# Image 1 of a fused wavelet and 1x1-convolution kernel: work on pairs of chunks, middle channels loaded first, new engine orders

## The chip, the cores and the metric

The kernel runs on the 8 cores of one Trainium2 chip. Each core takes 2 of the 16 images and nothing is exchanged between cores. The metric is the device time of one execution, of the slowest core, in microseconds (us); lower is better. It was measured three times before the change: 343.09, 343.47 and 344.0, median 343.47 us.

## The reference, cut to what matters

```
x = x + silu(batchnorm(conv0(groupnorm32(x))))      # layer 0
x = x + conv1(groupnorm32(x))                       # layer 1

conv0: channels 0..63: Haar transform, one band per group of 16 channels,
       a 3x3 (1x3, 3x1) depthwise filter on it, inverse Haar transform
       channels 64..255: unchanged
conv1: a 256x256 matrix W = softplus(P)*mask + 1e-3*eye applied to each pixel
```

x is (16, 256, 128, 128) in float32. Group normalization needs sums over a whole image. So each image has two barriers: no silu before the statistics of x are complete, and no product with W before the statistics of the new x are complete.

## The kernel before

**Tiles.** The kernel keeps an image in chunks of 128 partitions x 1024 float32 (512 KB). An image has 8 chunks of part A (channels 0 to 63, upper and lower half of the image side by side), 8 of part D (channels 192 to 255, likewise) and 16 of part C (the 128 middle channels). 45 slots of on-chip memory hold them, so image 1 is loaded into slots as image 0 leaves them.

**Stages of an image.** (1) Loads. (2) Statistics: `bn` on VectorE for each chunk (two `bn_stats`); part D of image 0 is measured with squares on ScalarE (`measure_d`) and sums on TensorE (`sums_d`) instead. `stats` gathers a part, TensorE averages over groups (also called `stats`), `scales` makes scale and shift. The indices of stats and scales are 0 for A, 1 for D, 2 for C. (3) Part A: `vertical` on GpSimd adds or subtracts rows, then `haar` on VectorE does the columns; a `haar` without a `vertical` in the GpSimd order does its own on VectorE (L933). `conv` does nine taps on TensorE (L512), `edges` corrects the borders on VectorE; `keep` copies image 1's result from PSUM to the buffer `u`. (4) Silu on ScalarE into a place (the buffers `silu` or `stage`, or PSUM), then x + silu: by VectorE (`add`), or by GpSimd as an accumulating DMA (`copy`). Then the squares, on ScalarE (`square`, L702) or VectorE (L990). (5) `stats2_ad`, `weights_ad`, `stats2_c`, `weights_c`: second statistics and the matrix scaled with them; `bias_sums` on TensorE and `bias` follow. (6) Products: 32 outputs of 128x1024. `product_t` is the share of A and D (pairs of 64-row matmuls, L543), `product_c` that of C (L551); both together are a `result`. Image 1's products are made of split float32r parts: ScalarE makes a `high` part, VectorE a `low` part. `empty` takes an output from its PSUM bank to a stage buffer, `store` sends it off.

**Two grains.** `GRAIN = (2, 1)`: image 0 does silus, adds and squares on two neighbouring chunks at a time (128x2048), image 1 on single chunks (128x1024).

**Orders.** Every engine's order is written out (`ACT_ORDER`, `DVE_ORDER`, `PE_ORDER`, `POOL_ORDER`, `SP_ORDER`), and each works in order: what waits holds up all that stands behind it. `setup0 0` heads VectorE's order. SP_ORDER holds loads and stores in one queue.

**What a late chunk waits for.** Image 1's first chunks have slots of their own, three wait for the convolutions' scratch memory (`conv_done`), and 19 wait until outputs of image 0 are complete (`mm_done`). In this kernel the 19 are D 7, 6, 5 and all of C. The waits, in order of the list `LATE`, are for 4 outputs (three chunks), then 8, 12, 16 (four chunks each) and 20 (the last four):

```
elif n and (part, q) in LATE:
    sp.wait_ge(mm_done, (LATE.index((part, q)) + MORE_STAGES) // 4 * 4 + 4)
```

PSUM has three banks for outputs (`RING = 3`): output e starts when output e - 3 is emptied. The stage buffers are two for the first four outputs and three after that.

## Time and profile before

| | us |
|---|---|
| median of three runs | 343.47 |
| profiled execution, its own time | 344.45 |
| span of its slowest core | 342.6 |
| spans of all cores | 333.8 to 342.6 |
| TensorE busy | 301.4 (88%) |
| VectorE busy | 264.0 (77%) |
| ScalarE busy | 227.5 (66%) |
| GpSimd busy | 38.9 (11%) |

The span goes from the first to the last instruction of the profiled core; the execution's own time has 1.85 us more around it. Times in the profile count from the start of the span. In the profile PE is TensorE, DVE is VectorE, ACT is ScalarE, POOL is GpSimd and SPq is the queue from which loads and stores are issued.

### The profile page before, as it was taken

What the parts mean: (1) busy time and instruction counts of PE and PEld (TensorE: products, weight loads), DVE (VectorE), ACT (ScalarE), POOL (GpSimd) and SP (SyncE); (2) the same over time, 40 slices, a digit from 0 to 9 for tenths busy, and PEclk for the clock granted to TensorE, in tenths of its full rate; (3) what the DMA queues carried; (4) which work ended last, traced back from release to release, by engine and by line L of the source; (5) the groups of instructions that cost most, each with busy time, mean ns of one, the idle gap of its engine ahead of it and who ended that gap; (6) DMA issues with size and microseconds to landing.
All of it is one profiled execution on the core that took longest, in us unless ns stands there. A gap on an engine that the chain in (4) does not pass through costs nothing.

```text
span 342.6 us, 3618 instructions; the slowest of 8 cores (333.8 to 342.6 us)
## 1 busy us (share of the span) xinstructions
PE 301.4 (88%) x1180; PEld 159.9 (47%) x1180; DVE 264.0 (77%) x503; ACT 227.5 (66%) x300; POOL 38.9 (11%) x44
## 2 busy tenths in 40 slices
PE   0198989639799899799999979999699999999994
PEld 0043434214344444244444323434477787777773
DVE  5798999999988995987679879999744645574640
ACT  4007996967999039629949869999646673634643
POOL 1362002465310000000000000122000000000000
PEclk9999999969989999899999998999899999999998
DMA  7999999982886736668879782989533543535354
GB/s 188 308 335 331 354 310 329 339 257 53 168 168 122 234 135 147 283 176 317 289 277 350 224 331 90 235 248 211 199 123 127 232 194 141 227 126 235 152 228 184
DMA packets 21155, 76.90 MB, mean 224 GB/s; under 512 B 2320, under 2 KB 3344, under 8 KB 20496
## 3 DMA queue, kind: packets, MB, share of 16 engines
q1 hardware_dynamic: 19552, 68.28, 56.4%
q0 software_dynamic: 1584, 8.39, 12.4%
q8 instruction: 9, 0.15, 0.2%
q14 instruction: 10, 0.08, 0.1%
HBM read 34.58 MB, written 33.55 MB: 199 GB/s over the span
## 4 chain that ended last, share of the span: by engine, by line
PE 56%; DVE 20%; DMA 13%; issue 5%; ACT 2%; POOL 1%; SPq 1%; ACTq 0%; DVEq 0%; POOLq 0%
PE mm L551 23%; PE mm L543 22%; DVE bnst L865 7%; DMA xs_all<-in_x 5%; PE mm L512 5%; DMA xs_all<-silu 5%; PE bias_scratch L492 4%; DMA out_x<-stage 3%; DVE xs_all L984 2%; DVE small_values L817 2%; ACT silu L678 2%; DVE xs_all L938 1%; DVE silu L990 1%; SPq L457 1%; PE bias_scratch L534 1%
## 5 line engine op out<-in xcount | busy, mean ns | idle before, releaser
L865 DVE BATCH_NORM_STATS2 bnst<-xs_all 128x6 f32<-128x512 f32 x100 | 62.1, 682 | 7.6 <-DMA xs_all<-in_x 7.5
L512 PE MATMUL mm<-xs_all,lhs 128*128 128x512 f32 x96 | 48.3, 658 | 17.6 <-DVE xs_all L938 17.6
L543 PE MATMUL mm<-xs_all,lhs 64*128 64x512 f32 x256 | 60.4, 612 | 0.8 <-ACT stage L731 0.6
L1085 DVE TENSOR_TENSOR parts<-xs_all,parts 128x1024 fp32r<-128x1024 f32 x32 | 38.4, 1221 | 20.8 <-ACT parts L723 20.6
L731 ACT ACTIVATE stage<-mm,small_values 128x1024 f32<-128x1024 f32 x26 | 28.8, 1108 | 32.7 <-PE mm L551 24.5
L702 ACT ACTIVATE junk<-xs_all 128x1024 fp8e4<-128x1024 f32 (+1 forms) x37 | 49.1, 1326 | 1.9 <-DVE xs_all L984 0.7
L543 PE MATMUL mm<-parts 64*128 64x512 f32 x384 | 48.8, 405 | 0.2 <-ACT xs_all L731 0.2
L551 PE MATMUL mm<-parts 128*128 128x512 f32 x192 | 46.5, 396 | 0.0
L723 ACT ACTIVATE parts<-xs_all 128x1024 fp32r<-128x1024 f32 x32 | 32.8, 1052 | 20.3 <-PE mm L551 13.9
L543 PEld LDWEIGHTS mm<-parts 64*128 64x128 f32 x384 | 36.9, 190 | 11.3 <-issue 2.1
L543 PEld LDWEIGHTS mm<-xs_all,lhs 64*128 64x128 f32 x256 | 24.0, 192 | 35.4 <-issue 33.0
L551 PEld LDWEIGHTS mm<-parts 128*128 128x128 f32 x192 | 35.3, 188 | 10.3 <-issue 2.5
L512 PEld LDWEIGHTS mm<-xs_all,lhs 128*128 128x128 f32 x96 | 19.7, 211 | 41.9 <-issue 41.9
L551 PE MATMUL mm<-xs_all,lhs 128*128 128x512 f32 x80 | 36.8, 610 | 2.1 <-DVE stage L1106 2.1
L1106 DVE TENSOR_SCALAR stage<-mm,small_values 128x1024 f32<-128x1024 f32 x18 | 23.1, 1283 | 18.4 <-PE mm L543 8.8
L678 ACT ACTIVATE silu<-xs_all,small_values 128x1024 f32<-128x1024 f32 (+1 forms) x26 | 33.7, 1296 | 3.5 <-DVE small_values L920 1.1
L731 ACT ACTIVATE xs_all<-mm,small_values 128x1024 f32<-128x1024 f32 x16 | 17.7, 1109 | 21.3 <-PE mm L551 13.7
L984 DVE TENSOR_TENSOR xs_all<-xs_all,silu 128x1024 f32<-128x1024 f32 (+1 forms) x19 | 24.0, 1277 | 3.7 <-ACT silu L678 3.7
L551 PEld LDWEIGHTS mm<-xs_all,lhs 128*128 128x128 f32 x80 | 14.6, 190 | 21.7 <-issue 18.8
L551 PE MATMUL mm<-last_c,lhs 128*128 128x512 f32 x48 | 24.4, 644 | 0.0
L512 PE MATMUL mm<-xs_all,u 128*128 128x512 f32 x48 | 21.9, 592 | 0.0
L694 ACT ACTIVATE junk<-xs_all 128x1024 fp8e4<-128x1024 f32 x8 | 8.4, 1056 | 19.9 <-DMA xs_all<-in_x 19.4
(129 smaller groups left out, 296.8 us busy)
## 6 DMA issues: line engine op xcount, KB each, us to landing
xs_all<-in_x SPq DMA_DIRECT2D x58, 512.0 KB, 13.0
out_x<-stage SPq DMA_DIRECT2D x44, 512.0 KB, 3.1
out_x<-xs_all SPq DMA_DIRECT2D x20, 512.0 KB, 2.8
last_c<-in_x SPq DMA_DIRECT2D x6, 512.0 KB, 19.5
xs_all<-stage POOLq DMA_DIRECT2D x3, 1024.0 KB, 7.0
xs_all<-silu POOLq DMA_DIRECT2D x6, 512.0 KB, 5.2
xs_all<-silu POOLq DMA_DIRECT2D x1, 1024.0 KB, 7.0
last_c<-silu POOLq DMA_DIRECT2D x1, 1024.0 KB, 7.0
```

Of the source, the lines that this page charges most:

```text
L492: last = pe.matmul(sums_bank(part), grp_half, chunk_of(part, 0, q)[:, h * HALF:(h + 1) * HALF], start=(of[0][2], 0) == (q, h), stop=(of[-1 ...
L512: last = pe.matmul(conv_bank(pb), tap_matrix(tap), cpad[:, pb * BROWS + dy:pb * BROWS + dy + BROWS, dx:dx + QW], start=tap == 0, stop=tap ...
L543: last = pe.matmul(buffer[:, a * HALF:(a + 1) * HALF], lhs_of[lanes, 1 + i, m * P:(m + 1) * P], chunk[lanes, :], start=first and i == 0, s ...
L551: last = pe.matmul(buffer[:, a * HALF:(a + 1) * HALF], lhs_of[:, 0, m * P:(m + 1) * P], chunk, start=first, stop=last_of_unit)
L678: act.activation(silu_unit(name, n, q), tile_of(part, n, q), ACT.Silu, scale=pas_s[:, n, part:part + 1], bias=pas_b[:, n, part:part + 1], ...
L702: act.activation(junk[:, 0:GRAIN[n] * CHUNK], x1, ACT.Square, saturate=False, accum_out=squares[:, n, column:column + 1]).then_inc(squared ...
L723: act.activation(in_two(high_tile(j)), halves(LAST, j)[0], ACT.Identity).then_inc(high_ready, 1)
L731: act.activation(stage_buffer(at), mm[at % RING][:, :], ACT.Identity, bias=bias[:, n, e % 2:e % 2 + 1]).then_inc(emptied_act, 1)
L865: last = dve.bn_stats(bnst[:, row + h, :], chunk_of(part, n, q)[:, h * HALF:(h + 1) * HALF])
L984: dve.tensor_tensor(x1, x1, silu_unit(name, n, k), ALU.add).then_inc(added_dve, 1)
L1085: dve.tensor_tensor(in_two(low_tile(j)), halves(LAST, j)[0], in_two(high_tile(j)), ALU.subtract) \
L1106: dve.tensor_scalar(stage_buffer(at), mm[at % RING][:, :], bias[:, n, e % 2:e % 2 + 1], None, ALU.add) \
```

## The change

- `GRAIN = (2, 2)`: image 1's silus, adds and squares take two chunks each. A pairs are neighbours; D pairs are (0,4), (5,6), (1,7), (2,3), whose slots lie apart, so the operand is a strided view of two slots.
- A silu of image 1 now has two places instead of three: place 0 (two thirds of the `silu` buffer) for A and D, and place 0 or `u` for C once all of A is through. So the silus of A, and those of D, follow one another through one place: each waits for the add or copy of the one before.
- Image 1's middle channels C are loaded before D. The chunks with slots of their own or waiting for `conv_done` are C 0 to 4; C 5 to 15 and then D 0, 4, 5, 6, 1, 7, 2, 3 are the 19 late ones. D's `bn` results go to the unused end of the `silu` buffer.
- `lhs_ready` becomes two semaphores, so that C's weights can come before those of A and D; the second half of `weights_c` waits for `bias_mm` of image 0, and `split_weights` for the last silus in `u`.
- `setup` is split in two, the second half behind the first `haar`s. A function `warm` is defined and not used by the new order.
- All five orders are new. Image 0 has 2 verticals on GpSimd instead of 6, image 1 has 6 instead of 7.

```
-GRAIN = (2, 1)
+GRAIN = (2, 2)
-EARLY_D = HAAR_SLOT - SPARE - POS
-AFTER_CONV = EARLY_D + SLOTS - HAAR_SLOT
+EARLY_C = HAAR_SLOT - SPARE - POS
+AFTER_CONV = EARLY_C + SLOTS - HAAR_SLOT
+LATE_D = (0, 4, 5, 6, 1, 7, 2, 3)
+D_PAIRS = ((0, 4), (5, 6), (1, 7), (2, 3))
...
-    late = [(D, q) for q in reversed(range(AFTER_CONV, POS))] + [(C, k) for k in range(PLACES)]
+    late = [(C, q) for q in range(AFTER_CONV, PLACES)] + [(D, q) for q in LATE_D]
...
 ACT_ORDER, before and after
-    measure_d0 6, exponentials0 0, measure_d0 1, silu_a0 0 1, measure_d0 2 7 3 4 0 5, square_a0 0 1, silu_d0 0 2
-    1 3, silu_a0 2, square_d0 1 2, silu_a0 3, square_d0 0, silu_c0 0 3 1, square_d0 3, silu_c0 4, square_a0 2 3,
-    silu_c0 5 6, square_c0 0, silu_c0 2, square_c0 3, silu_c0 7, square_c0 1 5 2, empty0 0 1 2 3, silu_a1 0 1 2
...
+    measure_d0 2, exponentials0 0, silu_a0 0, measure_d0 3 7 4 5 0 1, square_a0 0, measure_d0 6, silu_a0 1,
+    silu_d0 0 1 2, square_d0 1, square_a0 1, square_d0 0, silu_d0 3, square_d0 2, silu_a0 2 3, square_d0 3,
+    silu_c0 0 2 7 3, square_a0 2 3, silu_c0 5, square_c0 2, silu_c0 6, square_c0 3, silu_c0 1, square_c0 0,
+    silu_c0 4, square_c0 7 5 1, empty0 0 1 2 3, silu_a1 0, empty0 4, silu_a1 1, empty0 6, silu_a1 2 3, empty0 8
+    10 11, square_a1 2, empty0 12, square_a1 0, empty0 14, square_a1 1, empty0 15, silu_c1 0 7, square_c1 0,
+    silu_c1 2, square_c1 7, silu_c1 3 4, empty0 19, square_c1 2, silu_c1 5, empty0 20, square_c1 4, silu_c1 1,
+    square_c1 3, empty0 22, silu_d1 0, silu_c1 6, silu_d1 2, square_c1 1, silu_d1 3, square_c1 5, silu_d1 1,
+    empty0 27, square_d1 0, high1 0, square_d1 2, empty0 28, square_d1 3, high1 1 2, empty0 29 30, high1 3,
+    empty0 31, empty1 0, high1 4, empty1 1, high1 5 6 7, empty1 3 4, high1 8 9, empty1 5, high1 10, empty1 6,
...
 DVE_ORDER, before and after
-    setup0 0, haar0 0, bn_a0 2, haar0 1 2, bn_a0 3, haar0 3, raw_weights0 0, bn_a0 0 6 1, haar0 4, bn_a0 7 5 4,
-    haar0 5, stats0 0, scales0 0, haar0 6, edges0 0, bn_c0 2 3 4, edges0 1, haar0 7, bn_c0 13, made_weights0 0,
...
-    square_c0 4, add_c0 6, weights_ad0 0, square_c0 6, add_c0 7, square_c0 7, keep1 2, stats2_c0 0, keep1 3,
...
+    setup0 0, bn_a0 1, haar0 0 1, setup0 1, bn_a0 7 4 3, haar0 2 3, bn_a0 5 6, raw_weights0 0, bn_a0 0 2, stats0
+    0, haar0 4, scales0 0, edges0 0, haar0 5, bn_c0 1 11 10, haar0 6, add_a0 0, made_weights0 0, bn_c0 15,
+    edges0 1, haar0 7, bn_c0 12 4, stats0 1, bn_c0 14, scales0 1, bn_c0 2, add_a0 1, bn_c0 7 13, add_d0 1,
+    edges0 2, haar1 0, bn_c0 6, add_d0 0, bn_c0 0, add_d0 2, edges0 3, bn_c0 3, haar1 1, bn_c0 8 9 5, stats0 2,
+    haar1 2, scales0 2, add_a0 3 2, add_c0 0, haar1 3 4, add_c0 7, bn_a1 5, haar1 5, stats2_ad0 0, keep1 0,
+    haar1 6, bn_a1 0, keep1 1, bn_a1 1, haar1 7, add_c0 6, square_c0 6, keep1 2, weights_ad0 0, add_c0 4,
+    square_c0 4, stats2_c0 0, keep1 3, weights_c0 0, bn_a1 7, bias0 0, bn_a1 4 2 6 3, stats1 0, scales1 0,
+    edges1 0, bn_c1 0, edges1 1 2 3, bn_c1 1, add_a1 0, empty0 5, add_a1 1, empty0 7, add_a1 2, bn_c1 5 7 6 3 4,
+    empty0 9, add_a1 3, bn_c1 2, square_a1 3, bn_c1 11 8 9 10 14 13 12, empty0 13, bn_c1 15, stats1 2, scales1
+    2, empty0 16, bn_d1 6, add_c1 0, bn_d1 4, empty0 17, add_c1 7 2, empty0 18, bn_d1 0, add_c1 3 4, bn_d1 5 1 3
+    7 2, stats1 1, empty0 21, scales1 1, add_c1 1, add_d1 0, empty0 23 24, add_d1 2, empty0 25, add_d1 3,
+    square_c1 6, stats2_c1 0, empty0 26, weights_c1 0, low1 0, square_d1 1, stats2_ad1 0, low1 1, weights_ad1 0,
+    low1 2, bias1 0, low1 3 4 5, empty1 2, low1 6 7 8 9 10, empty1 7, low1 11, empty1 9, low1 12 13, empty1 10,
...
 PE_ORDER, after
+    sums_d0 7 2, conv0 0, stats0 0, conv0 1, sums_d0 0 5 6 1 4 3, stats0 1, conv0 2 3, stats0 2, conv1 0 1 2,
+    stats2_ad0 0, conv1 3, product_t0 0, stats2_c0 0, product_t0 1 2, bias_sums0 0, product_c0 0 1 2, result0 3,
+    stats1 0, product_t0 4 5, product_c0 4 6 5 7, product_t0 6 7 8 9 10, product_c0 8 9 10 11, product_t0 12 11
+    13, product_c0 14 12 13 15, product_t0 14 15 16, stats1 2, product_c0 16, product_t0 17, product_c0 17 18,
+    product_t0 18, result0 19, product_c0 20, product_t0 20, result0 21, product_c0 22, product_t0 22 23,
+    product_c0 23, stats1 1, product_c0 24 25, product_t0 24 25, product_c0 26, product_t0 26 27, product_c0 27
+    28, product_t0 28, stats2_c1 0, product_t0 29 30, product_c0 29 30 31, stats2_ad1 0, product_c1 0 1,
+    product_t0 31, product_t1 0, bias_sums1 0, product_t1 1 2 3 4, product_c1 2 3 4, result1 5, product_t1 6 7,
...
-    vertical0 0 2 4 5 6 7, vertical1 0, copy_d0 3, vertical1 1 2 3 4 5, copy_c0 3 4, vertical1 6, copy_c0 5 2,
-    copy_c1 7 2 6 12 3 11
+    vertical0 1 7, vertical1 0 1, copy_d0 3, vertical1 3 4, copy_c0 2, vertical1 6, copy_c0 3 5, vertical1 7,
+    copy_c0 1, copy_c1 5 6, copy_d1 1
...
 SP_ORDER, before and after
-    load_a0 0 3 1 2, weights0 2, load_a0 6, weights0 0, load_a0 4 5, load_d0 2, load_a0 7, load_d0 1 6, load_c0
...
+    load_a0 4, weights0 0, load_a0 1 3 0, load_d0 2 7, load_a0 7 5 2 6, load_c0 13 1, weights0 2, load_d0 3 6 0,
...
+    load_c0 5, load_a1 4 5 7, load_c0 3 8, load_a1 6 3, swap0 0, load_a1 2, load_c1 2 0, store0 0 1, load_c1 1,
+    store0 2, load_c1 7 5 4, store0 3 4, load_c1 3 6, store0 5, load_c1 10 9, store0 6 7, load_c1 8, store0 8 9,
+    load_c1 11, store0 10, load_c1 14 13 12 15, store0 11 12 13, load_d1 6 5 4, store0 14 15, load_d1 0, store0
+    16 17, load_d1 3 2 1 7, store0 18 19 20 21 22 23 24 25 26 27 28 29 30 31, store1 0 1 2 3 4 5 6 7 8 9 10 11
...
-    places, last_use = {}, {"psum": -3, 0: -2, 1: -1}
+    places, last_use = {}, {"psum": -3, 0: -2, 1: -1, "u": -1}
...
-            places[step] = [t for t in SILUS if t[1] == LAST].index(step) % SILU_UNITS
-            continue
-        allowed = ("psum", 0, 1) if added_by_dve(step) else (0, 1)
+            late = step[0] == "silu_c" and all(t in places for t in SILUS if t[:2] == ("silu_a", LAST))
+            allowed = (0, "u") if late else (0,)
+        else:
+            allowed = ("psum", 0, 1) if added_by_dve(step) else (0, 1)
...
+        def two_slots(one, two):
+
+            one, two = ((slot if slot < SLOT_C[0][KEPT_FROM] else slot - (PLACES - KEPT_FROM)) for slot in (one, two))
+            slots = xs_all[:, 0:own_slots * CHUNK + (SLOTS - HAAR_SLOT) * CHUNK].rearrange("p (s w) -> p s w", w=CHUNK)
+            low_slot, high_slot = min(one, two), max(one, two)
+            return slots[:, low_slot:high_slot + 1:high_slot - low_slot, :]
```

## Rows read from the trace of the kernel before

**Rows 1.** The shortest core: span, granted TensorE clock.

```profile
core 4: 333.8 us, clock 0.985
```

**Rows 2.** Windows: busy us of PE, PEld, DVE, ACT, POOL; then clock, DMA.

```profile
118.60:203.40 84.80, 80.56 (x268) 33.49 (x267) 70.12 (x131) 58.34 (x93) 0.00 (x0) 0.98 0.75 255
119.80:250.40 130.60, 122.63 (x418) 52.05 (x418) 111.04 (x226) 97.92 (x154) 5.19 (x6) 0.96 0.72 231
250.40:338.40 88.00, 87.94 (x542) 67.86 (x541) 45.62 (x39) 49.95 (x50) 0.00 (x0) 1.00 0.44 177
```

**Rows 3.** Waits of TensorE, 119.8 to 250.5 us: total, times, longest.

```profile
PE scratch L528 <- DVE small_values L1014: 3.0, 1, 3.0
PE scratch L518 <- DVE small_values L878: 2.2, 1, 2.2
PE mm L551 <- DVE stage L1106: 2.1, 1, 2.1
```

**Rows 4.** The chain that ended last: start, duration, what.

```profile
114.68 0.08 DVE small_values L1007
...
119.78 6.97 PE mm L551 x16
...
130.16 9.76 DMA out_x<-stage
...
190.61 8.87 DMA xs_all<-in_x
```

**Rows 5.** Timeline of TensorE: start, duration, operation, count, idle time before.

```profile
15.67 7.37 PE L512 MATMUL mm<-xs_all,lhs 128*128 128x512 f32 x12 [15.67 <-DVE xs_all L938]
...
178.95 7.14 PE L543 MATMUL mm<-xs_all,lhs 64*128 64x512 f32 x32
...
191.57 1.98 PE L551 MATMUL mm<-last_c,lhs 128*128 128x512 f32 x4
...
203.63 3.42 PE L551 MATMUL mm<-last_c,lhs 128*128 128x512 f32 x4
```

**Rows 6.** Timeline of VectorE, up to 78 us.

```profile
11.94 1.29 DVE L865 BATCH_NORM_STATS2 bnst<-xs_all 128x6 f32<-128x512 f32 x2 [1.62 <-DMA xs_all<-in_x]
13.14 1.51 DVE L933 SCALAR_TENSOR_TENSOR silu<-xs_all,cn 128x512 f32<-128x512 f32 x1
...
16.68 0.74 DVE L933 SCALAR_TENSOR_TENSOR silu<-xs_all,cn 128x512 f32<-128x512 f32 x1
...
27.84 0.36 DVE L878 SCALAR_TENSOR_TENSOR small_values<-small_values 128x1 f32<-128x1 f32 x1
...
31.00 0.21 DVE L920 SCALAR_TENSOR_TENSOR small_values<-small_values 128x1 f32<-128x1 f32 x1
...
73.59 0.22 DVE L878 SCALAR_TENSOR_TENSOR small_values<-small_values 128x1 f32<-128x1 f32 x1
...
77.68 0.21 DVE L920 SCALAR_TENSOR_TENSOR small_values<-small_values 128x1 f32<-128x1 f32 x1
```

**Rows 7.** Landing times of the loads issued at 1.18 and 7.99 us.

```profile
xs_all<-in_x SPq DMA_DIRECT2D x1, 512.0 KB, 6.1
...
xs_all<-in_x SPq DMA_DIRECT2D x1, 512.0 KB, 15.1
```

**Rows 8.** Groups by shape: busy us, mean ns of one, idle before.

```profile
L678 ACT ACTIVATE silu<-xs_all,small_values 128x1024 f32<-128x1024 f32 x24 | 29.5, 1230 | 3.1 <-DVE small_values L920 1.1 <-DMA xs_all<-silu 1.0 <-DVE xs_all L984 0.8
...
L702 ACT ACTIVATE junk<-xs_all 128x2048 fp8e4<-128x2048 f32 x12 | 22.8, 1904 | 0.8 <-DVE xs_all L984 0.4
...
L984 DVE TENSOR_TENSOR xs_all<-xs_all,silu 128x1024 f32<-128x1024 f32 x18 | 21.7, 1221 | 3.7 <-ACT silu L678 3.7
...
L678 ACT ACTIVATE silu<-xs_all,small_values 128x2048 f32<-128x2048 f32 x2 | 4.2, 2088 | 0.4 <-DVE xs_all L978 0.4
...
L984 DVE TENSOR_TENSOR xs_all<-xs_all,silu 128x2048 f32<-128x2048 f32 x1 | 2.3, 2280 | 0.0
```

**Rows 9.** Issues of accumulating DMAs on GpSimd: count, KB each, us to landing.

```profile
xs_all<-silu POOLq DMA_DIRECT2D x1, 1024.0 KB, 7.0
```

More of the change, by code:

```diff
@@ L188, in shares @@
 def shares(one, other):
-    def units(step):
-        place = PLACE_OF[step]
-        return {place} if step[1] == LAST else {0: {0, 1}, 1: {"stage"}, "psum": {"psum"}}[place]
-    return bool(units(one) & units(other))
+    return PLACE_OF[one] == PLACE_OF[other]
 def through(order, *step):
@@ L450, in load @@
                 first = (0, POS, 2 * POS)[part]
-                if n and part == D and EARLY_D <= q < AFTER_CONV:
+                if n and part == C and EARLY_C <= q < AFTER_CONV:
                     sp.wait_ge(conv_done, IMAGES * PAIRS)
@@ L567, in split_products @@
                 return last
+            weights_seen = set()
             def wait_bank(n, e):
@@ L582, in product_t @@
                     wait_bank(n, e)
-                if e == 0:
-                    pe.wait_ge(lhs_ready, 2 * n + 1)
+                if ("ad", n) not in weights_seen:
+                    pe.wait_ge(lhs_ad_ready, n + 1)
+                    weights_seen.add(("ad", n))
                 if n == LAST:
@@ L593, in product_c @@
                     wait_bank(n, e)
-                if e == 0:
-                    pe.wait_ge(lhs_ready, 2 * n + 2)
+                if ("c", n) not in weights_seen:
+                    pe.wait_ge(lhs_c_ready, n + 1)
+                    weights_seen.add(("c", n))
                 if n == LAST:
@@ L857, in made_weights, with bn_rows @@
                 last.then_inc(weights_made, 1)
-            bn_at = (0, 2 * POS, 0)
+            def bn_rows(part, n):
+                if n and part == D:
+                    return bnst_d
+                return bnst[:, 2 * POS:, :] if part == D else bnst
             def bn(part, n, q):
-                row = bn_at[part] + 2 * BNS["adc"[part], n].index(("bn_" + "adc"[part], n, q))
+                row = 2 * BNS["adc"[part], n].index(("bn_" + "adc"[part], n, q))
+                to = bn_rows(part, n)
                 dve.wait_ge(x_in[n][part][q], 16)
                 for h in range(2):
-                    last = dve.bn_stats(bnst[:, row + h, :], chunk_of(part, n, q)[:, h * HALF:(h + 1) * HALF])
+                    last = dve.bn_stats(to[:, row + h, :], chunk_of(part, n, q)[:, h * HALF:(h + 1) * HALF])
                 last.then_inc(dve_step, 1)
@@ L874, in stats @@
                 if chunks:
-                    of = bnst[:, bn_at[part]:bn_at[part] + 2 * chunks, :]
+                    of = bn_rows(part, n)[:, 0:2 * chunks, :]
                     dve.wait_ge(dve_step, steps[0])
```

122 lines of the change are left out of this document (54 added, 68 removed).

## The prediction, made before the result was known

> **What bounds the kernel now.** I read the cores first, then busy time by windows, then TensorE's waits, then the timelines of TensorE and VectorE. The profiled core is the slowest at 342.6 us; the shortest has 333.8 [rows 1], so stalls differ by core. From 250.4 us on TensorE is busy 87.94 of 88.0 us at full clock [rows 2]: 61 half products of image 1 at 1.44 us each, which the change leaves alone. After them come about 4 us of last output and store. So two stretches can move: from 119.8 us (first C product of image 0) to 250.4 us, and all that is ahead of 119.8 us.
>
> In the middle stretch TensorE has 61 half products of image 0. Four in a row take 7.14 us, of which 0.07 overlaps the next record: 1.77 each; one between two of the other kind takes 1.98, so 0.15 more per switch [rows 5]. The sum is 61 x 1.77 + 27 switches x 0.15 + three halves of image 1 x 1.44 + 2.3 for bias and statistics = 118.6 us. The stretch took 130.6 [rows 2]. The loss of 12 us is 7.3 us of three waits [rows 3] and nearly 5 us of short waits and low clock. The waits are: an output bank whose emptying waited for a store that took 9.76 us behind three loads [rows 4]; the statistics of C, after last loads that landed 8.87 us after issue [rows 4]; and C's second statistics.
>
> Ahead of 119.8 us the two barriers of image 0 set the pace: C's statistics end at 73.8 and its scales at 77.9 [rows 6], the C products begin at 119.8 [rows 4].
>
> **The change, part by part.**
>
> *Coarser work in image 1.* A silu of two chunks takes 2.09 us against 2 x 1.23, an add 2.28 against 2 x 1.22 [rows 8]. Of D and C 24 silus become 12: 12 x 0.37 = 4.4 us less on ScalarE, with the reading of sums some 6.5; adds save 13 x 0.16 = 2 us on VectorE. A silu on a strided pair of slots has no row; between one contiguous 2.09 and two singles at 2.46, I take 2.09, the nearest in shape; the four D silus on the path make at most 1.5 us of difference. None of this is TensorE work, so by itself it is worth only what it takes from waits.
>
> *Fewer verticals on GpSimd ahead of the first barrier.* Image 0 has two on GpSimd instead of six, so VectorE does four more: 4 x 0.74 = 3.0 us [rows 6]. Also A's chunk 0 is now fifth in the load queue. Landings: 1.18 + 6.1 = 7.3 us for the first and 7.99 + 15.1 = 23.1 for the eighth chunk [rows 7], or 1.75 us per 512 KB when the weights between are counted. Chunk 1 then lands at about 9.9, chunk 0 at 13.3, and VectorE idles some 5.5 us up to then instead of the 1.6 [rows 6]. One more vertical (0.74) and two haars fewer (-1.0) stand ahead of A's statistics: they end at 28.2 + 3.9 - 0.3 = 31.8. The first conv, which began at 15.7 [rows 5], waits for haars 0 to 2, now behind three `bn` and one vertical, at 24.2; with 8.3 us at full clock and up to 1.9 for low clock it holds TensorE until 33.5, and A's scales come at about 36.5 instead of 31.1 [rows 6]: +5.4. VectorE is then in work without a pause until C's statistics, as before (73.8 - 31.1 = 42.7); haar 5 and two verticals have moved into this stretch (+2.0), so they end at 81.2. One haar of image 1 with its own vertical stands ahead of the scales: they end at 85.6, 7.7 later.
>
> From there ScalarE has 8 silus and 8 squares of two chunks, 8 x 2.09 + 8 x 1.90 = 31.9 by rows 8, some 34.2 with reading the sums. The last square is done at 119.8; C's statistics, weights and bias then take 119.78 - 114.68 = 5.1 [rows 4]. C products start at about 125.0, against 119.8: +5.2 (one VectorE square fewer at the end gives 2.5 of the 7.7 back). Bounds: +3, if early landings are quicker; +8, if nothing is given back.
>
> At this place the Trainium skill (SBUF — State Buffer, "SBUF: two separate sides") says that a GpSimd operation and a VectorE one with two inputs in SBUF lock each other out of a shared port pair. The row of 1.51 us for the first own vertical against 0.74 for the next [rows 6] agrees: GpSimd was in a vertical then. By that rule fewer verticals there would make VectorE's own work quicker. I give this its case below.
>
> *The store stall.* The three loads that wait for 4 outputs now stand behind store 2 and ahead of store 3. Output 3 is done five halves after 125.0, at 134, store 3 lands some 10 us later, at 145; output 5 needs that buffer and its bank is wanted at 148. The wait of 2.1 us goes, with the low clock after it (some 1.9).
>
> *C before D.* All C loads are through by 12 outputs, so C's statistics, silus and most squares lie under TensorE's work. The last four loads are now D's and still wait for 20 outputs, 37 halves after 125.0, at about 191; with 8.9 to 9.5 us they land at 200.5. VectorE then is the tight one: between C's weights and D's statistics it has 21 + 8 `bn` of 1.2 us, 9 adds and a square of 2.28, 7 empties of 1.28, three statistics and two scales: about 75 us, where it had 70.1 of 84.8 [rows 2]. With its waits for silus (one place, so silu and add of A alternate) it ends D's statistics at about 206. TensorE gets there after 45 halves and 17 switches: 125.0 + 79.5 + 3 = 207.5. No wait, with 1.5 us to spare. The 2.2 us wait goes.
>
> *The end of image 0.* D's scales are ready at 210.2. Then four silus and three adds alternate through place 0: 4 x 2.09 + 3 x 2.28 = 15.2, with reads of sums and hand-overs 16.8, so 227. The last addition is a DMA of 1 MB, 7.0 us [rows 9] plus 0.9 to issue: 235. Square 2.3, statistics 1.1: 238; a `low` part 1.2: the first C product of image 1 at 239.2. TensorE has finished output 30 and C's half of 31 at 236.8, two waits for banks of 0.8 us included. So a wait of 2.4 us stands where 3.0 stood. The weights of A and D take nearly as long as C's (5.1 with the bias, [rows 4]), I take 4.6 us, from 239.2; TensorE fills that with two halves (2.9) and the last A-D half (1.9), then one half of image 1 and the bias: the point that lay at 250.4 comes at 247, and with a little low clock after the wait 247.5.
>
> *The sum.* 247.5 + 88.0 + 4.2 = 339.7 for the span, 2.9 less than before. The first stretch loses 5.2, the middle one gains 8.1. The profiled execution took 344.45, 1.85 more than its span, and stands 1.0 above the median; less 2.9 the median is 340.5. `setup` in two halves, the added semaphores and the wait for image 0's `bias_mm` cost nothing: the first is in the walk, the last has long been met.
>
> The 1.98 us group after the 2.2 us wait took 3.42 [rows 5], so a wait of this length costs nearly twice itself. The Trainium skill (TensorE: Matmul & The Clock Gate, "What's actually happening") says the clock falls to 1.2 GHz when the array was idle and comes back only after sustained work; by it, short waits of 0.8 us would cost no more than themselves, as I have counted them.
>
> **The rivals.**
>
> *The early stretch is not longer (A).* If VectorE's own operations gain from GpSimd's absence, or the first conv is not what A's scales wait for, C products start at 120 as before. For it: TensorE had slack there. Against it: 3 us of verticals and 4 us of idle are plain in the queue. The time is 340.5 - 5.2 = 335.3. Chance 0.20.
>
> *The store stall comes back (B).* Three loads still stand ahead of store 3, and cores differ by 9 us [rows 1], so on the slowest core one wait of 2 us with its low clock may stay: 340.5 + 3.9 = 344.4, or 343.5 where it overlaps D's wait. Chance 0.14.
>
> *VectorE's queue becomes the bound (C), the one on the slow side.* D's `bn`, statistics and scales stand behind empties and adds in one queue with 7 us of air in 82. If they end over 4.5 us later than I say (late D loads, ten hand-overs from ScalarE of 0.5), TensorE waits: the 1.5 us of slack are used, each further microsecond moves the alternating chain and the end one for one, and a wait of over 2 us adds 1.7 of low clock. At a slip of 6 us: 340.5 + 4.5 + 1.7 = 346.7. For it: the queue is fuller than before. Against it: the air. Chance 0.26.
>
> **How the numbers follow.** The forecast, 338.5 to 342.4, has 0.40. A measurement of this kernel can tell about 0.3% (1 us) from no change, so the border of faster is 342.4 and of slower 344.5. Faster: forecast 0.38 + A 0.19 = 0.57. Within: 0.15, mostly B. Slower: C 0.25 and a part of B = 0.28. The range of 8 in 10 takes in A and most of C: 334 to 347.5; the bounds of the early shift alone (+3 to +8) give 338.3 to 343.3.
>
> **What the profile after will show.** First conv at about 24 us instead of 15.7; C's statistics of image 0 at about 81; first C product of image 0 at 125. In TensorE's waits no store wait near 140, a small one at D's statistics near 207, one of 2 to 3 us at the second statistics near 237. The stretch of image 1's last 61 halves again 88 us. The prediction is wrong if that first C product comes before 122 or after 128, or if TensorE waits over 3 us at D's statistics.

## The result, and the profile after

The changed kernel takes 344.53 us (median of 20 runs), against 343.16 us of the kernel before in 20 runs beside it. The ratio is 1.0048, with a 95% interval of 1.0026 to 1.0069, so it is slower by half a per cent. I had forecast 340.5 and a gain of 0.9%. A repeat (`after_again`, below) gave 1.0021 [0.9998, 1.0044], an interval that just includes no change.

The slowest core of the profiled execution has a span of 342.0 us, where it had 342.6; the shortest has 336.9 [rows 1: 333.8].

```profile
core 1: 336.9 us, clock 0.978
...
core 4: 342.0 us, clock 0.975
```

One core of one execution misleads here, since cores of one profile differ by up to 9 us. So the table has, over the eight cores of each profile, the mean of the start of the same TensorE instruction (us from the start of the span; "end of image 0" is the end of image 1's `bias_sums`, the point that lay at 250.4 on the core that I had read):

| mean of 8 cores | before, two profiles | after, two profiles |
|---|---|---|
| A's statistics, image 0 | 27.9, 27.8 | 31.0, 30.6 |
| C's statistics, image 0 | 73.4, 73.4 | 76.7, 76.4 |
| first C product, image 0 | 118.1, 117.5 | 120.1, 119.9 |
| D's statistics, image 1 | (another order) | 205.7, 204.3 |
| second statistics of A and D, image 1 | (another order) | 239.1, 237.4 |
| end of image 0 | 246.6, 245.8 | 247.9, 246.3 |
| first C product to end of image 0 | 128.4, 128.4 | 127.8, 126.4 |
| all waits of TensorE in that stretch | 7.2, 7.6 | 7.5, 6.1 |

The early stretch is longer by some 2.2 us (forecast 5.2), the middle one shorter by 0.6 to 2.0 (forecast 8.1), the last one the same. Two profiles of one and the same kernel differ by up to 1.6 us at the end of image 0, so a milestone of a single profile below shows nothing finer than that. Windows of core 4 after, for [rows 2]; columns are busy us of PE, PEld, DVE, ACT and POOL, then clock, DMA share, GB/s:

```profile
120.20:207.70 87.50, 83.01 (x271) 32.84 (x270) 72.83 (x119) 55.14 (x58) 0.85 (x1) 1.00 0.84 260
120.20:250.00 129.80, 121.14 (x410) 50.13 (x409) 106.81 (x199) 87.52 (x90) 2.97 (x3) 0.99 0.79 239
250.00:338.00 88.00, 87.47 (x553) 67.49 (x552) 56.26 (x48) 42.16 (x42) 0.00 (x0) 1.00 0.46 185
```

The last 88 us are full as before (TensorE busy 87.5). In the middle, ScalarE is busy 87.5 us instead of 97.9 and VectorE 106.8 instead of 111.0, as the coarser work should give, and TensorE loses 8.7 us in 129.8 all the same. Its waits there (total, times, longest), for [rows 3]:

```profile
PE mm L571 <- DVE stage L1142: 2.4, 1, 2.4
PE mm L563 <- DVE stage L1142: 1.9, 2, 1.6
PE mm L571 <- ACT stage L754: 1.1, 1, 1.1
PE mm L563 <- DVE xs_all L1142: 1.0, 1, 1.0
PE mm L571 <- DVE xs_all L1142: 0.8, 1, 0.8
PE mm L571 <- DVE parts L1118: 0.6, 1, 0.6
PE scratch L538 <- DVE small_values L908: 0.5, 1, 0.5
```

L1142 and L754 are the emptyings of output banks. The three large waits of before are gone, and in their place stand smaller ones, nearly all for a bank. Behind what did its emptying stand in its engine's order? At 155.45 behind a silu of A; at 158.44 and 176.19 behind runs of `bn`, which are no coarser than before (in the second one, `bn`s waited 1.6 us for loads); at 218.85 behind the add of D's first silu, which itself was late. Where they lie, from the timeline of TensorE (in brackets the idle time before the group), for [rows 5]:

```profile
155.45 1.98 PE L571 MATMUL mm<-xs_all,lhs 128*128 128x512 f32 x4 [1.07 <-ACT stage L754]
158.44 5.42 PE L563 MATMUL mm<-xs_all,lhs 64*128 64x512 f32 x24 [1.00 <-DVE xs_all L1142]
176.19 1.99 PE L563 MATMUL mm<-xs_all,lhs 64*128 64x512 f32 x8 [1.64 <-DVE stage L1142]
...
218.85 2.73 PE L571 MATMUL mm<-last_c,lhs 128*128 128x512 f32 x4 [2.41 <-DVE stage L1142]
221.51 4.60 PE L563 MATMUL mm<-xs_all,lhs 64*128 64x512 f32 x16
...
242.00 3.00 PE L571 MATMUL mm<-parts 128*128 128x512 f32 x12 [0.63 <-DVE parts L1118]
```

The groups behind the wait of 2.41 us took 2.73 and 4.60 us instead of 1.98 and 3.70 (granted clock 0.71 from 218.8 to 221.5, 0.79 from there to 226); those behind the waits of 1.00 to 1.64 took their usual time. Statistics are waited for by 0.5 us at most on this core: D's ran on VectorE until 207.5 and TensorE came to them at 207.7.

The store wait did not vanish either. It went to VectorE. The store of output 3 left late behind three loads and took longer (the chain; for [rows 4]), and VectorE, which empties output 5 into the same stage buffer, stood still (its timeline):

```profile
130.70 11.48 DMA out_x<-stage
...
203.27 9.73 DMA xs_all<-silu
...
217.78 10.29 DMA xs_all<-u
```
```profile
142.27 1.28 DVE L1142 TENSOR_SCALAR stage<-mm,small_values 128x1024 f32<-128x1024 f32 x1 [4.03 <-DMA out_x<-stage]
148.95 2.29 DVE L1008 SCALAR_TENSOR_TENSOR xs_all<-silu,xs_all 128x2048 f32<-128x2048 f32 x1 [1.99 <-ACT silu L691]
```

The last two rows of the chain are additions by DMA of 1 MB: 9.7 and 10.3 us, where [rows 9] had 7.0. The first of them holds place 0, through which all silus of D go. ScalarE's timeline shows that chain of D:

```profile
213.08 2.09 ACT L700 ACTIVATE silu<-xs_all,small_values 128x2048 f32<-128x2048 f32 x1 [2.32 <-DMA xs_all<-silu]
...
217.63 2.09 ACT L700 ACTIVATE silu<-xs_all,small_values 128x2048 f32<-128x2048 f32 x1 [0.28 <-DVE xs_all L1014]
...
226.76 2.09 ACT L700 ACTIVATE silu<-xs_all,small_values 128x2048 f32<-128x2048 f32 x1 [0.47 <-DVE xs_all L1014]
```

The early stretch, VectorE first and then TensorE, for [rows 6, 5]:

```profile
10.87 1.29 DVE L895 BATCH_NORM_STATS2 bnst<-xs_all 128x6 f32<-128x512 f32 x2 [4.42 <-DMA xs_all<-in_x]
13.44 0.75 DVE L963 SCALAR_TENSOR_TENSOR xs_all<-xs_all,cn 128x512 f32<-128x512 f32 x1 [1.28 <-DMA xs_all<-in_x]
...
18.23 3.66 DVE L895 BATCH_NORM_STATS2 bnst<-xs_all 128x6 f32<-128x512 f32 x6 [1.50 <-DMA xs_all<-in_x]
...
26.54 0.67 DVE L872 SCALAR_TENSOR_TENSOR u<-stage 128x512 f32<-128x512 f32 x1
...
30.25 0.22 DVE L908 SCALAR_TENSOR_TENSOR small_values<-small_values 128x1 f32<-128x1 f32 x1
...
32.46 0.22 DVE L840 SCALAR_TENSOR_TENSOR small_values<-small_values 128x1 f32<-128x1 f32 x1
```
```profile
16.57 6.35 PE L512 MATMUL bias_scratch<-xs_all,cn 128*128 128x512 f32 x8 [16.57 <-DMA xs_all<-in_x]
23.12 5.42 PE L532 MATMUL mm<-xs_all,lhs 128*128 128x512 f32 x12 [0.20 <-DVE xs_all L968]
28.38 2.74 PE L532 MATMUL mm<-xs_all,u 128*128 128x512 f32 x6
```

The first convolution begins at 23.1 instead of 15.7 and ends at 31; A's statistics stand behind it on TensorE. Up to C's statistics VectorE waits 7.0 us for loads of x where it waited 1.8, and is busy for 70.5 us instead of 71.3 (means of the cores): the loads are what lengthens this stretch, not work.

### The profile page after: what moved, and what is told of

The parts are those of the page before. It is cut to its first block, busy times and chain, and to the rows that moved or that the text cites. A ratio compares the mean times of both kernels' runs of the same rounds, so it can differ in the third digit from the quotient of the medians.

```text
span 342.0 us, 3508 instructions; the slowest of 8 cores (336.9 to 342.0 us)
## 1 busy us (share of the span) xinstructions
PE 299.4 (88%) x1180; PEld 157.6 (46%) x1180; DVE 267.2 (78%) x489; ACT 211.0 (62%) x230; POOL 23.8 (7%) x31
## 4 chain that ended last, share of the span: by engine, by line
DVE 32%; PE 32%; DMA 19%; issue 7%; ACT 5%; SPq 2%; POOL 2%; DVEq 0%; ACTq 0%; POOLq 0%
PE mm L563 16%; PE mm L571 15%; DVE bnst L895 10%; DMA xs_all<-in_x 7%; DMA out_x<-stage 6%; DVE xs_all L1014 3%; DMA xs_all<-u 3%; DMA xs_all<-silu 3%; DVE xs_all L1008 3%; SPq L471 2%; DVE xs_all L968 2%; DVE stage L1142 1%; DVE small_values L840 1%; DVE silu L1020 1%; DVE small_values L843 1%
## 5 line engine op out<-in xcount | busy, mean ns | idle before, releaser
L895 DVE BATCH_NORM_STATS2 bnst<-xs_all 128x6 f32<-128x512 f32 x84 | 52.2, 679 | 8.2 <-DMA xs_all<-in_x 8.1
L1118 DVE TENSOR_TENSOR parts<-xs_all,parts 128x1024 fp32r<-128x1024 f32 x32 | 38.3, 1220 | 15.8 <-ACT parts L746 15.8
L725 ACT ACTIVATE junk<-xs_all 128x2048 fp8e4<-128x2048 f32 x25 | 47.5, 1902 | 4.5 <-DVE xs_all L1014 3.4
L754 ACT ACTIVATE stage<-mm,small_values 128x1024 f32<-128x1024 f32 x24 | 26.5, 1106 | 33.7 <-PE mm L571 15.4
L532 PE MATMUL mm<-xs_all,lhs 128*128 128x512 f32 x96 | 45.7, 628 | 1.6 <-DVE xs_all L968 1.6
L563 PE MATMUL mm<-parts 64*128 64x512 f32 x384 | 46.7, 394 | 0.1
L1142 DVE TENSOR_SCALAR stage<-mm,small_values 128x1024 f32<-128x1024 f32 x20 | 25.6, 1280 | 18.7 <-PE mm L571 9.5
L571 PE MATMUL mm<-xs_all,lhs 128*128 128x512 f32 x80 | 36.4, 602 | 1.1 <-ACT stage L754 1.1
L512 PE MATMUL bias_scratch<-xs_all,cn 128*128 128x512 f32 x32 | 16.8, 687 | 16.6 <-DMA xs_all<-in_x 16.6
L700 ACT ACTIVATE silu<-xs_all,small_values 128x2048 f32<-128x2048 f32 x10 | 20.9, 2087 | 3.6 <-DMA xs_all<-silu 2.3
L512 PEld LDWEIGHTS bias_scratch<-xs_all,cn 128*128 128x128 f32 x32 | 7.0, 223 | 25.4 <-issue 25.4
L1014 DVE TENSOR_TENSOR xs_all<-xs_all,silu 128x2048 f32<-128x2048 f32 x7 | 16.0, 2283 | 3.0 <-ACT silu L700 3.0
## 6 DMA issues: line engine op xcount, KB each, us to landing
xs_all<-u POOLq DMA_DIRECT2D x1, 1024.0 KB, 10.3
```

Source lines behind the costliest of these rows:

```text
L512: last = pe.matmul(sums_bank(part), grp_half, chunk_of(part, 0, q)[:, h * HALF:(h + 1) * HALF], start=(of[0][2], 0) == (q, h), stop=(of[-1 ...
L532: last = pe.matmul(conv_bank(pb), tap_matrix(tap), cpad[:, pb * BROWS + dy:pb * BROWS + dy + BROWS, dx:dx + QW], start=tap == 0, stop=tap ...
L563: last = pe.matmul(buffer[:, a * HALF:(a + 1) * HALF], lhs_of[lanes, 1 + i, m * P:(m + 1) * P], chunk[lanes, :], start=first and i == 0, s ...
L571: last = pe.matmul(buffer[:, a * HALF:(a + 1) * HALF], lhs_of[:, 0, m * P:(m + 1) * P], chunk, start=first, stop=last_of_unit)
L700: act.activation(unit_of(name, n, q), tile_of(part, n, q), ACT.Silu, scale=pas_s[:, n, part:part + 1], bias=pas_b[:, n, part:part + 1], ac ...
L725: act.activation(to, x1, ACT.Square, saturate=False, accum_out=squares[:, n, column:column + 1]).then_inc(squared_act, 1)
```

## The experiments

Where more than one run was taken, the ratio is to runs of the kernel before on the same chip. The changed kernel itself has 1.0021 to 1.0048 on that scale.

**The changed kernel once more.** No edit.

> The changed kernel once more, unchanged, as the base of the runs beside it. In the two profiles at hand the mean over the eight cores of the start of the first C product of image 0 is 118.1 us before and 120.1 after, and of the end of image 1's bias sums 246.6 before and 247.9 after. If the loss is real and sits there, this run has again 120.0 (within 0.5) and 247.9 (within 1), and a time of 1.003 to 1.007 of the kernel before. If the difference of the two profiles was chance, these means move by over 1 us.

Measured: 1.0021 [0.9998, 1.0044], first C product at 119.9, end of image 0 at 246.3. The time is just under the 1.003 that I had set. The early loss was seen again. The end of image 0 moved by 1.6 us, more than I had allowed, so the loss at that point was in part chance. The time was above 1 twice, once clear of it.

**The early orders of before.** Everything ahead of image 0's C products from the orders of before, everything behind from the new ones:

```
 ACT/DVE/PE/POOL/SP_ORDER
-    (changed, up to image 0's last C squares, conv1 and bias0)
+    (the kernel before's)
```

> The changed kernel with the orders of the kernel before for all that is ahead of image 0's C products (loads, verticals, haars, statistics, silus of image 0), and the new orders behind it. Theory 1, the loss is the early orders and what is won there reaches the end: mean start of the first C product back from 120.1 to 118.1, end of image 1's bias sums from 247.9 to about 246, time 0.994 of the changed kernel, 0.999 of the one before. Rival, the middle stretch is bound by something that does not start with the C products (D's late loads, copies, the alternating chain through place 0): start at 118.1 but the bias sums stay at 247 to 248 and the time within 0.2% of the changed kernel.

Measured: 0.9962 [0.9940, 0.9984]; the first C product comes at 117.7 instead of 120.1 (mean of the cores), A's statistics at 27.9. Against the changed kernel (1.0021 beside it) that is 0.6%, as theory 1 said: the early orders cost the whole loss, and the new orders behind them are worth 0.4% by themselves. The end of image 0 stands at 246.5 in this profile, no sooner than in the second profile of the changed kernel; the gain shows in the times of 12 runs, not in this one profile, which is of the slowest of them.

**Image 0's verticals back on GpSimd.**

```
-vertical0 1 7, vertical1 0 1, ...
+vertical0 1 0 4 5 6 7, vertical1 0 1, ...
```

> The changed kernel with one edit: image 0's verticals 0, 4, 5, 6 and 7 are back on GpSimd, so VectorE's queue up to C's first statistics is shorter by five operations of 0.74 us, 3.7 us. Theory 1 (VectorE's own verticals are what lengthens the stretch up to the first C product): C's statistics of image 0 come at about 73.5 instead of 76.7 (mean of the cores), the first C product at 117.5 to 118.5 instead of 120.1, and the ratio to the kernel before falls from 1.003 to 0.996 to 0.999. Rival (GpSimd and VectorE hinder each other, or the order of the loads decides): what the verticals save, slower haars, bn and additions take back; the first C product stays within 0.5 us of 120.1 and the ratio stays 1.002 to 1.005.

Measured: 1.0103 [1.0067, 1.0139]; C's statistics at 77.5, the first C product at 121.4, 0.8 us beyond the bound of my rival. Vertical 7 was on GpSimd already, so VectorE's queue lost four operations of 0.74 us and not the five that I counted, and got longer. Its timeline says why (core 4):

```profile
15.04 0.49 DVE L968 SCALAR_TENSOR_TENSOR xs_all<-xs_all,cn 128x256 f32<-128x256 f32 x1 [4.30 <-POOL xs_all L794]
...
26.22 1.52 DVE L872 SCALAR_TENSOR_TENSOR u<-stage 128x512 f32<-128x512 f32 x1
...
32.37 1.28 DVE L840 SCALAR_TENSOR_TENSOR small_values<-small_values 128x1 f32<-128x1 f32 x1
```

The same instructions took 0.67 (L872) and 0.22 us (L840) in the kernel above. GpSimd's timeline for the same moments:

```profile
25.92 1.27 POOL L794 TENSOR_TENSOR silu<-silu,xs_all 128x512 f32<-128x512 f32 x1
...
32.37 1.26 POOL L794 TENSOR_TENSOR xs_all<-xs_all 128x512 f32<-128x512 f32 x1
```

VectorE's L840 began with the addition at 32.37 and ended with it at 33.65; L872 began 0.3 us into the other one and could do its own work only behind it. So 0.85 and 1.06 us were lost in the two meetings, more than the 0.74 of an own vertical each. Up to C's statistics the mean of the cores is: 3.0 us of own verticals saved, 2.2 more in L840, L872 and the haars (L968), and 1.5 more of waits (4.5 for GpSimd's verticals came, some 4 for loads went). `bn_stats` kept its 0.68 us throughout. GpSimd's vertical 0 comes 0.8 us later than VectorE's own did. The Trainium skill (SBUF — State Buffer, "SBUF: two separate sides") says that a VectorE operation with two inputs in SBUF and a GpSimd one that reads SBUF lock each other out for a whole instruction. L872 and L840 have two inputs, `bn_stats` has one; the trace agrees. By it a vertical on GpSimd is not free for VectorE.

**The load queue.** Two single runs (345.6 and 346.9 us), for their milestones. First A's chunk 0 ahead, then also all of A ahead of D's chunks 2 and 7 and the first convolution ahead of their sums:

```
-load_a0 4, weights0 0, load_a0 1 3 0, load_d0 2 7, load_a0 7 5 2 6, ...
+load_a0 0, weights0 0, load_a0 1 3 4, load_d0 2 7, load_a0 7 5 2 6, ...   (chunk0_first)
+load_a0 0, weights0 0, load_a0 1 3 4 7 5 2 6, load_d0 2 7, ...            (a_before_d)
-sums_d0 7 2, conv0 0, stats0 0      +conv0 0, stats0 0, sums_d0 7 2       (a_before_d)
```

> The changed kernel with A's chunk 0 first in the load queue and chunk 4 in its place. My term for this: VectorE's wait of 1.3 us ahead of the first haar goes and A's first statistics (31.0 us on TensorE, mean of the cores) come 1.3 us sooner, 29.7; C's statistics too. Rival: VectorE then waits 1.3 us longer for chunk 7, which is seventh in the queue behind two chunks of D; A's statistics stay at 31.0 within 0.3, C's at 76.7.

> As chunk0_first, and D's chunks 2 and 7 are loaded behind all of A; their sums follow the first convolution and its statistics on TensorE. If the loads set A's statistics: VectorE's waits of 1.3 and 1.5 us go, the first convolution begins at about 20.5 instead of 23.1 and A's statistics come at 28.5 to 29. If the first convolution runs in part at the low clock because nothing ran on TensorE before it (my term of up to 1.9 us), it takes 9 to 10 us instead of 7.8 and A's statistics come at 30 to 30.5. Rival: VectorE's queue sets them, 31.0. In the first case C's statistics and the first C product come 2 us sooner too, 74.7 and 118.1.

Measured: with chunk 0 first A's statistics stay at 30.9 and C's at 76.6; the wait moved to the next late chunk (VectorE's timeline):

```profile
10.14 1.29 DVE L895 BATCH_NORM_STATS2 bnst<-xs_all 128x6 f32<-128x512 f32 x2 [3.42 <-DMA xs_all<-in_x]
18.64 3.66 DVE L895 BATCH_NORM_STATS2 bnst<-xs_all 128x6 f32<-128x512 f32 x6 [3.29 <-DMA xs_all<-in_x]
```

With A ahead of D the first convolution starts 3.4 us sooner (on core 4), takes 2.9 us longer, and A's statistics come at 30.5; D's then come 2 us late, and with them C's (78.8) and the first C product (122.2) (TensorE and VectorE):

```profile
19.70 8.29 PE L531 MATMUL mm<-xs_all,lhs 128*128 128x512 f32 x12 [19.70 <-DVE xs_all L967]
```
```profile
30.72 0.29 DVE L935 TENSOR_SCALAR small_values<-scratch 128x1 f32<-128x1 f32 x1 [2.53 <-PE scratch L537]
52.35 0.16 DVE L917 TENSOR_REDUCE small_values<-squares 128x1 f32<-128x8 f32 x1 [2.79 <-PE bias_scratch L511]
```

The same 12 matmuls took 5.42 us where sums had run ahead of them and 8.29 us as TensorE's first work. So three things stand within 3 us of each other at that place: VectorE's queue, the loads, and the convolution. Neither of these two edits gave anything.

**Store 3 ahead of the three loads.**

```
-store0 2, load_c1 7 5 4, store0 3 4
+store0 2 3, load_c1 7 5 4, store0 4
```

> The changed kernel with store 3 of image 0 ahead of the three loads of C that wait for 4 outputs. In the trace VectorE idles 4.0 us at 138 us, for the buffer of that store. Theory, VectorE's queue bounds the middle stretch: that idle goes, the adds of A come 3 to 4 us sooner, and image 1's bias sums end 1.5 to 3 us sooner (245 to 246.5), time 0.992 to 0.996 of the changed kernel. Rival, the queue catches up because later waits (C's loads that need 12 outputs, the copies) stand at fixed points of TensorE's progress: the idle goes, but the bias sums end within 0.7 us of 247.9 and the time is the same.

Measured: 1.0004 [0.9984, 1.0023], 0.2 to 0.4% below the changed kernel, inside the scatter of its two measurements. The end of image 0 stands at 246.3, as in the second profile of the changed kernel. So little of the stall reached the end, as the rival said. VectorE's wait of 4.03 us is 0.28, and waits for A's silus take part of it (its timeline):

```profile
139.10 1.28 DVE L1142 TENSOR_SCALAR stage<-mm,small_values 128x1024 f32<-128x1024 f32 x1 [0.28 <-PE mm L571]
141.99 2.29 DVE L1008 SCALAR_TENSOR_TENSOR xs_all<-silu,xs_all 128x2048 f32<-128x2048 f32 x1 [1.60 <-ACT silu L691]
...
147.47 2.29 DVE L1008 SCALAR_TENSOR_TENSOR xs_all<-silu,xs_all 128x2048 f32<-128x2048 f32 x1 [1.72 <-ACT silu L691]
```

A's silus (3.1 us) and adds (2.3 us) alternate through place 0, so they set their own pace.

**Bank emptyings ahead of coarse work.**

```
-silu_a1 2 3, empty0 8          +silu_a1 2, empty0 8, silu_a1 3
-bn_c1 6 3 4, empty0 9          +bn_c1 6, empty0 9, bn_c1 3 4
-bn_c1 14 13 12, empty0 13      +bn_c1 14 13, empty0 13, bn_c1 12
-add_c1 1, add_d1 0, empty0 23  +add_c1 1, empty0 23, add_d1 0
```

> The changed kernel with four emptyings of banks moved ahead of coarse work that they stood behind: output 9 ahead of two bn of VectorE, output 8 ahead of a silu of A on ScalarE, output 13 ahead of one bn, output 23 ahead of the first addition of D. Theory (the short waits of TensorE for banks are what the middle stretch loses): these waits, 1.0, 1.0, 1.6 and 2.4 us with low clock after the last, shrink by 3 to 4 us in sum, and the ratio to the kernel before falls from 1.003 to 0.992 to 0.995. Rival (the chain of D's silus and additions through one place sets the end of the stretch): TensorE gets through its products sooner, but waits as much longer for the second statistics; the second statistics of A and D stay within 0.5 us of 238.5 (mean of the cores), TensorE's sum of waits stays near 7, and the ratio stays 1.001 to 1.005.

Measured: 0.9996 [0.9971, 1.0021], between theory and rival. The four waits shrank as the theory said, from 3.8 and 3.4 us in the two profiles of the changed kernel to 0.4 (means of the cores). But TensorE's waits for statistics grew from 1.6 and 1.0 us to 4.0, so that all its waits together are 6.9, between 7.5 and 6.1. These waits stand at C's first and second statistics (TensorE, core 7):

```profile
176.47 0.38 PE L537 MATMUL scratch<-small_values,cn 128*128 128x2 f32 x2 [1.70 <-DVE small_values L907]
...
227.50 0.38 PE L547 MATMUL scratch<-small_values,cn 128*128 128x2 f32 x2 [2.38 <-DVE small_values L1043]
```

VectorE makes the statistics in the same queue: TensorE now reached them before VectorE did. The second statistics of A and D came at 238.8, within my rival's bound, but what held TensorE was mostly C's statistics and not D's chain.

**C's pair 6 sooner.** Silu of C 6 ahead of D's first and kept in `u`, the add of C 1 ahead of D's scales.

> The changed kernel with image 1's silu of C pair 6 ahead of the first silu of D on ScalarE, which waits there 2.3 us for the copy of C pair 5, and the addition of C pair 1 ahead of D's scales on VectorE, so that pair 6 finds its place free. Its copy, which took 10.3 us, then ends 4 to 5 us sooner. Theory, the copies' landings (9.7 and 10.3 us instead of the 7.0 that I took) set the end of the middle stretch: VectorE's wait of 1.4 us at 226.7 goes, C's second statistics come 1.5 to 2.5 us sooner, bias sums at 246 to 246.5, time 0.995. Rival, the chain silu, add, silu, add of D through one place sets it: C's statistics come sooner but the bias sums stay within 0.5 us.

Measured: 1.0035 [1.0016, 1.0055]. No gain: the copy ended some 10 us sooner (issued at 208.9 instead of 216.9 on core 0, 8.0 us instead of 10.3), but C's second statistics came at 230.0 instead of 228.5 and 227.4, against both expectations. On the profiled core D's scales were done 6.0 us after D's statistics instead of 3.8, by the add put ahead of them.

**The DMA that holds place 0.** First the silu of C's pair 5 ahead of emptying and square, then behind both emptyings:

```
-empty0 19, square_c1 2, silu_c1 5, empty0 20, square_c1 4
+silu_c1 5, empty0 19, square_c1 2, empty0 20, square_c1 4   (copy5_sooner)
+empty0 19, silu_c1 5, empty0 20, square_c1 2 4              (copy5_behind_empty)
```

> The changed kernel with one edit: the silu of C's pair 5, which is added by a DMA out of place 0, goes ahead of a square and of an emptying on ScalarE. Theory (the silus of D go one by one through place 0, and the first of them waits 2.3 us for this DMA to land; this chain sets the second statistics): the DMA lands 2 to 3 us sooner, D's first silu starts at about 211 instead of 213.1, the second statistics of A and D come 2 us sooner (237 instead of 239.1), and the ratio to the kernel before falls from 1.003 to 0.997. Rival (ScalarE and VectorE are both full from there to the second statistics, so the waits only move): ratio within 0.0015 of the changed kernel's.

> The changed kernel with the silu of C's pair 5 ahead of the square of pair 2, as in copy5_sooner, but with both emptyings kept ahead: empty 19, silu, empty 20, then the square. If copy5_sooner gave nothing because its silu held up empty 19 and so the product behind it (TensorE waited 0.9 to 1.9 us for that bank, and D's statistics came 1.4 us later), then here D's statistics stay at 205.7, the wait of D's first silu of 2.3 us is 0 to 0.5, the second statistics of A and D come at 237 to 237.5, and the ratio is 0.997 to 1.000. If D's chain has other slack: ratio 1.002 to 1.005, as the changed kernel's.

Measured: 1.0065 [1.0037, 1.0093] and 1.0027 [1.0005, 1.0050]. In the first the wait of D's first silu is gone, but the emptying held up by the silu is paid by TensorE (its timeline, core 0), and D's statistics come at 207.1 instead of 205.7:

```profile
200.88 1.98 PE L570 MATMUL mm<-last_c,lhs 128*128 128x512 f32 x4 [1.12 <-ACT stage L753]
```

In the second D's statistics stay at 205.6, but the DMA took 10.8 us on core 0 and D's silu still waited 1.25 there (0.27 on core 5). The second statistics came at 238.6, between the 239.1 and 237.4 of the changed kernel. So the 2 us of the theory are not there, and a smaller gain on the changed kernel is not shown.

**Squares to ScalarE.** `square_c1 6` and `square_d1 1` moved from VectorE to ScalarE.

> The changed kernel with the last square of C and one of D moved from VectorE to ScalarE, 4.6 us less in VectorE's queue at the end of image 0. Theory (VectorE's queue is what the second statistics wait for): they come 1 to 2 us sooner, at 236.5 to 237.5, and the ratio falls by 0.003 to 0.006. Rival (the chain of D's silus, additions and last copying DMA sets it): ratio unchanged within 0.002, or 0.5 to 1 us longer because ScalarE now has the two squares behind the last silu.

Measured: 1.0132 [1.0096, 1.0168], 0.8 to 1.1% above the changed kernel, or about 3 to 4 us where the rival had at most 1. ScalarE does the last square of D at the very end (its timeline, core 4):

```profile
224.72 2.09 ACT L699 ACTIVATE silu<-xs_all,small_values 128x2048 f32<-128x2048 f32 x1 [0.47 <-DVE xs_all L1013]
...
237.71 1.91 ACT L724 ACTIVATE junk<-xs_all 128x2048 fp8e4<-128x2048 f32 x1
```

From the end of D's last silu to the end of the last square it is 12.8 us, against 10.6 in the changed kernel (the last on VectorE, 228.8 to 239.4). That is 2.2 us of the loss; ScalarE has no air there.

**Together.** The early orders of before, the four emptyings and store 3; then with each of the two edits for pair 5.

> The orders of the kernel before up to the C products of image 0, the changed ones behind them, with the four emptyings moved as in the kernel of the banks and store 3 ahead of the three loads. If the early loss and the bank waits add up: early alone gave 0.996, with 2 us more of the middle 0.990. If the chain of D sets the end of the middle stretch whatever the banks do: 0.994 to 0.997, as the early orders alone gave. VectorE should show no wait over 1 us at 138.

> The same edit in the kernel that has the early orders of before, four emptyings sooner and store 3 first. There the first silu of D waited 2.3 us for the DMA, but D's scales were only 0.6 us older than it. So 0.5 us sooner by the theory, 0.989 instead of 0.991; by the rival no change.

> The same edit in the kernel with the early orders of before, four emptyings sooner and store 3 first. There D's first silu can gain only about 0.6 us. First theory: 0.986 to 0.989 against 0.991 and 0.987 of the two earlier forms; rival: 0.990 to 0.992.

Measured: 0.9908 [0.9877, 0.9939], 0.9872 [0.9835, 0.9908], 0.9855 [0.9830, 0.9880]. The last is 338.3 us, the fastest: 1.4% under the kernel before. The first is near my sum of the early loss and the bank waits (0.990), the others lie on the side of the theory. VectorE still waits 1.6 us near 138, for a silu of A. Against `early` (0.9962) the emptyings and store 3 give 0.5%, and 1.1% with pair 5 as well. Alone, on the changed kernel, emptyings, store 3 and pair 5 gave some 0.4, 0.3 and 0.1%. What pair 5 adds here (0.5%) is less sure: the intervals of the first and the last just overlap, and one profile each doesn't show it (end of image 0 at 243.1, 243.3 and 242.8).

**The kernel before, a second profile.**

> The kernel before, unchanged, for a second profile of its middle stretch. If the 12 us of loss that I read between the first C product of image 0 and the last 61 halves were in part the profiled core's own: mean of the cores 126 to 129 us for that stretch (first profile 128.5), against 130.6 of the core that I read. Rival: 130 to 131 on the mean too.

Measured: 128.4 us on the mean of the cores, as in the first. The core that I had read was 2.2 us above that.

## Why the prediction was wrong, by its own steps

The time lay inside my range, but it went the other way. The sum was to be +5.2 - 8.1; on the mean of the cores it was about +2.2 - 1.3. That the time is off by 4 us and not by 7 is luck: the loss was overestimated by 3.0 and the gain by 6.8.

*Early stretch, +5.2: mis-sized, measured about +2.2.* The first C product came at 120.2, ahead of the 122 that I had named as the sign of being wrong, and C's statistics at 76.7 instead of 81. The first convolution at 24.2 was nearly right (23.1), and so was the reason, A's late chunks. Two terms were wrong. The "up to 1.9 for low clock" was 0, since D's sums ran on TensorE just ahead (5.42 us for the 12 matmuls; 8.29 without such work). And the +2.0 for a haar and verticals up to C's statistics did not show: from A's to C's statistics it is 45.7 us after and 45.5 before. `vert` shows why: what VectorE pays for its own verticals (3.0 us for four) it saves in operations that GpSimd no longer holds up (2.2) and in waits (1.5). That was my rival A for this part; for the whole stretch it was wrong, as `early` shows.

*Store stall, 2.1 + 1.9 gone: right for the profiled core, too large for the others.* Output 3's store landed at 142.2 instead of 145, after the emptying of output 5 wanted it at 138.2. I asked when the bank is wanted, not what stands behind the emptying on VectorE. TensorE did not wait there, and by `store3_first` VectorE's stall cost 0.2 to 0.4%, no more than the scatter. But in the kernel before, this wait was 1.0 us on the mean of the cores, half of what I took to be won.

*C before D, no wait at D's statistics: right in the clock (207.5 and 207.7 against 206 and 207.5), wrong in the sum. This is the step that failed.* I let TensorE go from the first C product through 45 halves and 17 switches in 82.5 us without one wait for a bank. It took 87.5 on the profiled core (120.2 to 207.7): 4.0 us of waits for emptyings, 0.5 for C's statistics and 0.5 of rest. On the mean of the cores it took 85.6 and 84.4 in the two profiles. The times agree only because the early stretch was overestimated by as much. What an emptying stands behind in its own queue was nowhere in my sum: I had priced coarse work by what it saves. `banks` shows that these waits go when the emptyings are put ahead, and that most of them come back at statistics which VectorE then has later: TensorE's banks and its statistics hang on the same full queue. Coarse silus account for 1.3 of the 4.0 us, runs of `bn` of the old size for 2.6. No run had the new orders with the fine grain, so how much of this is the grain and how much the order stays open.

*The end of image 0.* D's scales at 210.2 were nearly right (211.1). The chain of four silus and three adds takes 15.8 us, nearly as I said (16.8), but begins 2.0 us after the scales, since pair 5's DMA took 9.7 us instead of 7.0. The last addition took the 7.0 us that I had priced and landed at 236.4 instead of 235, and a `low` part held its square up by 0.8 more. Hence second statistics at 241 instead of 238, and image 1's first C product at 242.0 instead of 239.2. The wait of 2 to 3 us that I had expected there was 0.6. It came earlier and for something else: 2.4 us at 218.85, for output 23's bank, behind the add of D's late first silu (2.0 and 2.2 us on the mean of the cores), with 1.6 of slower groups after it.

*What could be won.* I read 12 us of loss on the slowest core. 2.2 of these were that core's own, as the mean over the cores and the second profile show. The metric does take the slowest core, but that lies above the mean of the cores in the changed kernel too: by 2.9 us on average over the runs, and by 3.3 in the kernel before. So luck of this kind isn't won. The missing 6.8 us of gain are then, on the mean of the cores: 2.2 that were never there, 2.5 up to D's statistics and 2.1 behind them. For profiled core against profiled core the middle missed its 122.5 by 7.3: 5.0 and 2.3. Rivals B and C described neither: no store held TensorE up, and it did not wait for D's statistics (0.4 and 0 us on the mean).

*Still open:* why the DMA additions near 203 and 217 take 9.7 to 10.8 us. The DMA share of those two stretches is 1.02 and 0.87 on the changed kernel, but 0.82 where an addition took 7.0 us (229.4 to 236.4), and in `c6_sooner` the second one took 8.0 us at a share of 0.99. So the share alone doesn't explain it, and no run varied the other traffic by itself.
